# As du, split term and skip term moved and TensorE ordered by pairs of units, with dt*x*B of 3 states per phase on GpSimd and of 3 on ScalarE in token-major form

## The diff under test

- The u = du*B of states 3, 6 and 9 (5, 9 and 13 before) is made on GpSimd.
- The u of states 7, 10 and 13 is made in token-major form: TensorE transposes B and du once per phase, ScalarE copies them to SBUF and scales eight 128x128 tiles of du by a column of B, and TensorE transposes the eight tiles back into the PSUM banks where VectorE scans them. VectorE has ten products per phase in place of thirteen.
- du = dt*x of phases 1 to 3 and the last subtraction of the split of B go from VectorE to GpSimd.
- D_skip*x is added by TensorE as a product with diag(D_skip); the ScalarE pass and the GpSimd addition for it are gone.
- TensorE adds y by halves, two units per pair of units, behind the spreading ahead. The slots of the steps between units are set anew. C's ring has 10 rows in place of 12.

```diff
@@ -62,9 +62,10 @@
     NG = NT // TPG
     NPH = NL * NSEQ
     GU = 4
-    CR = NS - 4
-    POOLED = (5, 9, 13)
-    SPREAD = [n for n in range(NS) if n not in POOLED]
+    CR = NS - 6
+    POOLED = (3, 6, 9)
+    TURNED = (7, 10, 13)
+    SPREAD = [n for n in range(NS) if n not in POOLED + TURNED]
     NU = len(SPREAD)
     NQ = NS // GU
...
         o3 = o2 + 4 * CAP
         pool_u = [big[:, CR + i, :] for i in range(len(POOLED))]
+        token_u = [big[:, CR + len(POOLED) + i, :].rearrange("p (c d) -> p c d", d=D) for i in range(2)]
+        duT = big[:, CR + len(POOLED) + 2, :].rearrange("p (c d) -> p c d", d=D)
         hid = [flat[:, o3 + i * FC * CAP:o3 + (i + 1) * FC * CAP].rearrange("p (f c) -> p f c", f=FC) for i in range(2)]
         picked = [a_ring[:, 2 * k:2 * k + 2, :].rearrange("p a b -> p (a b)").rearrange("p (j d) -> p j d", d=D)
                   for k in range(TOPK)]
...
             return NU * p + sum(1 for m in SPREAD if m <= n)
 
+        def turned_before(p, n):
+
+            return len(TURNED) * p + TURNED.index(n)
+
+        def spread_to(u):
+
+            p, n = divmod(u, NS)
+            return (NS - len(POOLED)) * p + sum(1 for m in range(n + 1) if m not in POOLED)
+
         def pooled_before(p, n):
...
@@ -278,16 +294,16 @@
         HID_RING, OUT_RING = 2, 2
 
 
-        Y_LAG = 3
-        SKIP_UNIT = 2
-        PE_POST = (7, 7, 10, 10)
-        PE_PREP = (18, 19, 22, 23)
-        ACT_POST = (4, 6, 8)
-        ACT_PREP = (12, 13, 15)
-        DVE_POST = (7, 8)
-        DVE_PREP = (11, 12, 14)
-        PE_ROUTER = (21, 31, 31)
-        ACT_ROUTER = (14, 14)
+        PE_POST = ((1, 1), (1, 1), (2, 1), (2, 1))
+        PE_PREP = ((4, 0), (4, 0), (4, 1), (4, 1))
+        PE_TURN = ((6, 0), (7, 1))
+        ACT_POST = (5, 7, 9)
+        ACT_PREP = (12, 14, 14, 15)
+        DVE_POST = (7, 7)
+        DVE_PREP = (10, 12)
+        POOL_PREP = (11, 12)
+        PE_ROUTER = ((5, 1), (7, 1), (7, 1))
+        ACT_ROUTER = (15, 15)
         DVE_ROUTER = (12, 12)
...
             v.iota(iota_cap[:, :], [[CAP, NE]], 0, 0, allow_small_or_imprecise_dtypes=True).then_inc(consts_ready, 1)
 
-            def add_skip(p):
-
-                pool.wait_ge(skip_ready, p + 1)
-                pool.wait_ge(g_ready, H_RING + NS * p + SKIP_UNIT + 1)
-                slot_ = g_ring[:, SKIP_UNIT % GU, :]
-                v.tensor_tensor(slot_, slot_, bc[:, :], ALU.add).then_inc(skip_added, 1)
+            def last_part(p):
+                pool.wait_ge(split_second, p + 1)
+                pool.wait_ge(g_ready, H_RING + NS * (p - 1) + POOL_PREP[0] + 1)
+                v.tensor_tensor(split[p % 2][64:96, 0:HALF], rest[64:96, 0:HALF], part[64:96, 0:HALF], ALU.subtract)\
+                    .then_inc(split_ready, 1)
+                pool.wait_ge(split_ready, 2 * (p + 1))
+
+            def input_step(p):
+
+                pool.wait_ge(dt_sum, p + 1)
+                v.tensor_tensor(du[:, p % 2, :], dt[:, p % 2, :], h_in(p), ALU.mult).then_inc(dt_ready, 1)
 
             pool.sem_inc(g_ready, H_RING)
             for p in range(NPH):
@@ -470,8 +491,10 @@
                     product(n)
                     if n + 3 in POOLED:
                         step_product(POOLED.index(n + 3))
-                    if n == SKIP_UNIT + 1:
-                        add_skip(p)
+                    if p + 1 < NPH and n == POOL_PREP[0]:
+                        last_part(p + 1)
+                    if p + 1 < NPH and n == POOL_PREP[1]:
+                        input_step(p + 1)
...
                 if p > 0:
-                    act.wait_ge(skip_added, p)
+                    act.wait_ge(c_stored, 32 * p)
                 v.activation(bc[:, 0:HALF], bc_banks(p), ACT.Identity, bias=bbc[:, l:l + 1]).then_inc(bc_ready, 1)
                 v.activation(split[p % 2][:, 0:HALF], bc_banks(p)[0:96, :], ACT.Identity, bias=bbc[0:96, l:l + 1])\
                     .then_inc(bc_ready, 1)
@@ -589,15 +617,32 @@
                 v.activation(part[64:96, 0:HALF], rest[64:96, 0:HALF], ACT.Copy).then_inc(split_second, 1)
                 v.activation(split[p % 2][32:64, 0:HALF], rest[32:64, 0:HALF], ACT.Copy).then_inc(split_ready, 1)
 
-            def skip(p):
-
-                act.wait_ge(c_stored, 32 * (p + 1))
-                act.wait_ge(split_ready, 2 * (p + 1))
-                v.activation(bc[:, :], h_in(p), ACT.Copy, scale=cols[:, 1, p // NSEQ:p // NSEQ + 1])\
-                    .then_inc(skip_ready, 1)
+            def copy_btok(p):
+                act.wait_ge(btok_psum, p + 1)
+                v.activation(btok[:, p % 2, :, :].rearrange("p c n -> p (c n)"),
+                             two_banks(p)[:, 0:TPG * NSPLIT * NS], ACT.Copy).then_inc(btok_ready, 1)
+
+            def copy_duT(p):
+                act.wait_ge(duT_psum, p + 1)
+                act.wait_ge(zeroed, 16 * 2)
+                v.activation(duT[:, :, :].rearrange("p c d -> p (c d)"), two_banks(p), ACT.Copy).then_inc(duT_ready, 1)
+
+            def weigh_by_b(p, n):
+
+                k = turned_before(p, n)
+                act.wait_ge(duT_ready, p + 1)
+                act.wait_ge(btok_ready, p + 1)
+                if k >= 2:
+                    p2, i2 = divmod(k - 2, len(TURNED))
+                    act.wait_ge(b_ready, spread_to(NS * p2 + TURNED[i2]))
+                for c in range(NSPLIT * TPG):
+                    h, q = divmod(c, TPG)
+                    last = v.activation(token_u[k % 2][:, c, :], duT[:, c, :], ACT.Copy,
+                                        scale=btok[:, p % 2, q, NS * h + n:NS * h + n + 1])
+                last.then_inc(token_u_ready, 1)
 
             def gelu(p, h=None):
-                act.wait_ge(y_ready, p + 1)
+                act.wait_ge(y_added, G_RING + NS * (p + 1))
                 v.activation(part_of(work[:, 0, :], h), part_of(two_banks(p), h), ACT.Gelu).then_inc(gelu_done, 1)
                 if h != 0:
                     v.preload_act_table_set("natural_log_exp_and_others")
@@ -637,9 +682,9 @@
             log_part(0)
             for g in range(NG - 2, NG):
                 copy_hT(g)
+            copy_btok(0)
             for p in range(NPH):
-                skip(p)
-                act.wait_ge(dt_ready, p + 1)
+                act.wait_ge(dt_sum, p + 1)
                 pieces = {}
                 if p > 0:
                     for n, piece in zip(ACT_POST, (gelu, centre, root)):
@@ -648,7 +693,7 @@
                     pieces.setdefault(ACT_ROUTER[0], []).append(lambda: [deviation(g) for g in range(NG // 2)])
                     pieces.setdefault(ACT_ROUTER[1], []).append(lambda: [copy_z2T(g) for g in range(NG // 2)])
                 if p + 1 < NPH:
-                    for n, piece in zip(ACT_PREP, (b_and_c, second_part, softplus_parts)):
+                    for n, piece in zip(ACT_PREP, (b_and_c, second_part, softplus_parts, copy_btok)):
                         pieces.setdefault(n, []).append(lambda piece=piece: piece(p + 1))
                 for n in range(NS):
                     u = NS * p + n
@@ -658,6 +703,10 @@
...
                         a_ = bank(2 * (n % 2), 2)
                     v.activation(a_, dt[:, p % 2, :], ACT.Exp, scale=negA[:, p // NSEQ, n:n + 1]).then_inc(a_ready, 1)
+                    if n == 4:
+                        copy_duT(p)
+                    if n in TURNED:
+                        weigh_by_b(p, n)
                     for piece in pieces.get(n, []):
...
                 dve.wait_ge(relu_done, p + 1)
                 dve.wait_ge(dt_parts, p + 1)
-                own.link(v.tensor_tensor(dt[:, p % 2, :], work[:, 0, :], work[:, 1, :], ALU.add))
-                v.tensor_tensor(du[:, p % 2, :], dt[:, p % 2, :], h_in(p), ALU.mult).then_inc(dt_ready, 1)
+                v.tensor_tensor(dt[:, p % 2, :], work[:, 0, :], work[:, 1, :], ALU.add)\
+                    .then_inc(dt_sum, 1)
+                if p == 0:
+                    dve.wait_ge(dt_sum, 1)
+                    v.tensor_tensor(du[:, p, :], dt[:, p, :], h_in(p), ALU.mult).then_inc(dt_ready, 1)
 
             first_rest(0)
             second_rest(0)
@@ -954,12 +1006,12 @@
                     pieces.setdefault(DVE_ROUTER[0], []).append(lambda: [decoded(g) for g in range(NG // 2)])
                     pieces.setdefault(DVE_ROUTER[1], []).append(lambda: [normalise(g) for g in range(NG // 2)])
                 if p + 1 < NPH:
-                    for n, piece in zip(DVE_PREP, (first_rest, second_rest, step_size)):
+                    for n, piece in zip(DVE_PREP, (first_rest, step_size)):
                         pieces.setdefault(n, []).append(lambda piece=piece: piece(p + 1))
                 for n0 in range(0, NS, 2):
                     for n in range(n0, n0 + 2):
                         if n in SPREAD:
-                            dve.wait_ge(b_ready, products_to(NS * p + n))
+                            dve.wait_ge(b_ready, spread_to(NS * p + n))
```

(128 more changed lines are left out.)

## What the kernel has to compute

```python
for i in range(2):                       # layers
    A = -jnp.exp(A_log[i])
    Bm = h_in @ W_B[i] + b_B[i]          # (batch, token, 16)
    Cm = h_in @ W_C[i] + b_C[i]
    dt = jax.nn.softplus(h_in @ W_dt[i] + b_dt[i])
    a = jnp.exp(dt[..., None] * A)       # (batch, token, 128, 16)
    u = (dt * h_in)[..., None] * Bm[:, :, None, :]
    _, h = jax.lax.associative_scan(_combine, (a, u), axis=1)   # h_t = a_t h_(t-1) + u_t
    y = jnp.einsum('bln,bldn->bld', Cm, h) + D_skip[i] * h_in
    y = jax.nn.gelu(y, approximate=False) @ W_mix[i] + b_mix[i]
    y = layernorm(y) * ln_g[i] + ln_b[i]
    h_in = h_in + y
```

## Where the time went without the edit

| | before |
|---|---|
| time, median of 3 runs | 483.92 us (480.78 to 484.55) |
| the profiled execution's own time | 483.07 us |
| span of the profiled execution | 481.3 us |
| TensorE matmul busy | 318.6 us (66%) |
| VectorE busy | 344.0 us (71%) |
| ScalarE busy | 184.6 us (38%) |
| GpSimd busy | 307.0 us (64%) |

### Its profile

The page is one execution under the profiler, slowest core; times in us unless marked ns, Lnnn a source line. Parts: engine busy times, 40 slices in busy tenths (PEclk is TensorE's granted clock), DMA queues, the critical chain, the costliest instruction groups (busy, mean ns, idle before and its releaser), DMA issues.

```text
span 481.3 us, 4113 instructions
## 1 busy us (share of the span) xinstructions
PE 318.6 (66%) x1128; PEld 169.5 (35%) x1128; DVE 344.0 (71%) x611; ACT 184.6 (38%) x240; POOL 307.0 (64%) x204
## 2 busy tenths in 40 slices
PE   0299543788489686797858976784400899999900
PEld 0155211233124232232322423342400588778700
DVE  6677769899999999999999899679660122231115
ACT  1024583348328383383832832044110232333102
POOL 5769505999469895798947987325775044554432
PEclk9999875799889997998967989789555699999975
DMA  4503569907963079820797200020111143443035
GB/s 97 100 11 150 248 146 307 373 13 209 310 235 87 0 183 287 283 87 0 185 313 254 90 0 0 0 88 29 56 41 44 33 124 90 122 123 96 17 108 160
DMA packets 41465, 61.36 MB, mean 127 GB/s; under 512 B 7730, under 2 KB 17515, under 8 KB 41190
## 3 DMA queue, kind: packets, MB, share of 16 engines
q1 hardware_dynamic: 38630, 56.58, 38.5%
q0 software_dynamic: 2816, 4.57, 3.3%
HBM read 51.30 MB, written 11.08 MB: 130 GB/s over the span
## 4 chain that ended last, share of the span: by engine, by line
DVE 36%; PE 22%; issue 18%; POOL 7%; DMA 7%; ACT 6%; SPq 1%; DVEq 0%; POOLq 0%; PEldq 0%; ACTq 0%
PE ps L1044 21%; DVE h_ring L976 19%; DVE ps L963 5%; POOL x_rows L485 4%; DMA big<-in_W 3%; POOL big L421 2%; ACT a_ring L660 2%; DVE tok L785 1%; DVE h_ring L1031 1%; DMA a_ring<-y_tok 1%; DVE split L829 1%; ACT ps L660 1%; ACT L603 1%; DVE ps L835 1%; DVE du L937 1%
## 5 line engine op out<-in xcount | busy, mean ns | idle before, releaser
L461 POOL TENSOR_TENSOR g_ring<-h_ring,big 128x1024 f32<-128x1024 f32 x64 | 153.7, 2414 | 73.0 <-DVE h_ring L976 47.2
L1044 PE MATMUL ps<-g_ring,ident 128*128 128x512 f32 x256 | 138.6, 674 | 0.9 <-POOL g_ring L461 0.6
L976 DVE TENSOR_TENSOR_SCAN h_ring<-a_ring,ps 128x1024 f32<-128x1024 f32 x52 | 116.9, 2274 | 7.2 <-issue 6.8
L1044 PE MATMUL ps<-split,sel 96*128 96x512 bf16 (+1 forms) x136 | 47.0, 413 | 64.4 <-DVE h_ring L976 60.7
L1044 PE MATMUL ps<-big 128*128 128x128 f32 (+1 forms) x448 | 76.3, 328 | 3.5 <-DMA big<-in_W 1.3
L1044 PEld LDWEIGHTS ps<-g_ring,ident 128*128 128x128 f32 x256 | 55.0, 217 | 58.8 <-issue 51.9
L497 POOL DMA_INDIRECT y_tok<-big,dest_i x40 | 38.9, 972 | 54.2 <-DVE big L1014 43.5
L660 ACT ACTIVATE a_ring<-dt,negA 128x1024 f32<-128x1024 f32 x52 | 56.9, 1138 | 33.4 <-DVE du L937 21.7
L1044 PEld LDWEIGHTS ps<-big 128*128 128x128 f32 x448 | 60.2, 195 | 17.1 <-issue 6.3
L963 DVE TENSOR_TENSOR ps<-du,ps 128x1024 f32<-128x1024 f32 x52 | 62.0, 1213 | 1.7 <-PE ps L1044 1.5
L681 ACT ACTIVATE big<-ps,b_sb 128x640 f32<-128x640 f32 x32 | 25.4, 795 | 75.5 <-PE ps L1044 75.5
(11 more groups left out here) (167 smaller groups left out, 354.3 us busy)
## 6 DMA issues: line engine op xcount, KB each, us to landing
big<-c_dram SPq DMA_DIRECT2D x64, 512.0 KB, 8.9
big<-b_dram SPq DMA_DIRECT2D x24, 256.0 KB, 8.9
big<-in_W SPq DMA_DIRECT2D x16, 256.0 KB, 3.2
x_rows<-big SPq DMA_DIRECT2D x1, 2600.0 KB, 9.6
big<-x_rows SPq DMA_DIRECT2D x8, 325.0 KB, 3.2
y_tok<-big SPq DMA_DIRECT2D x1, 2048.0 KB, 14.0
a_ring<-y_tok SPq DMA_DIRECT2D x8, 256.0 KB, 4.7
out<-h_ring SPq DMA_DIRECT2D x4, 256.0 KB, 2.5
```

The costliest lines, as they stand in the source:

```text
L461: v.tensor_tensor(g_ring[:, n % GU, :], h_ring[:, n % GU, :], big[:, u % CR, :], ALU.mult)\
L976: v.tensor_tensor_scan(h_ring[:, n % GU, :], a_, u_, 0.0, ALU.mult, ALU.add).then_inc(scanned, 1)
L1044: return v.matmul(out_ap, lhsT, rhs, start=start, stop=stop)
```

## A guess before measuring

The prediction took VectorE to bound the kernel from about 71 to 305 us. Gross gain 28 us less 25 us of new waits, front and tail about unchanged, left 3 to 4 us: 480 us, range 469 to 491.

## Measured

Run time went up by 2.4%.

The changed kernel took 494.31 us (median of 4 runs, 492.48 to 496.85) against 482.96 us before (4 runs, 480.78 to 484.55): 1.0242 times as long, 95% interval 1.0171 to 1.0312. The forecast was 480 us with 469 to 491 as the range, so the time lies above it.

A forecast was written before the change was run, and what follows sets the result against it.

The forecast's parts named there:

- What VectorE loses: VectorE: three products fewer per phase (13.4 us in four phases), du and second rest in three (14.4); gross gain 28 us.
- The wait ahead of scan 7 for the scaled and transposed tiles: VectorE, state 7: a tiles, scalings and transposes take 6.6 us against two scans of 4.45; 2 us, four times 8.
- The wait for the root behind scan 7: VectorE's normed step: at least three passes of 1.1 us, about 4.5 with the variance product queued; 13 us in three phases.
- The wait for the spreading of unit 11: VectorE, product 11: state 10 has no product to hide the spreading; about 0.9 us, four times 3.6.
- TensorE at 51, GpSimd at 50 us a phase, so nothing more is likely to be won.: Engine loads per phase after the change: against 51 us for VectorE, so little further gain was expected.
- The sum: Whole kernel: gross gain 28 us less new waits of 25 us, a net gain of about 3 to 4 us.
- The part behind the last scan: Kernel's tail: claimed to stay about as it is, like the front.
- The strongest way to slower: TensorE's waits for scaled tiles hold up next spreads by 3 us per phase, 492 us; slower by over 1% given 0.24.

## Afterwards

### Why the prediction was wrong

The changed kernel took 494.3 us against 483.0 before, 2.4% more; forecast were 480 us, with 491 as the upper end. (A unit is one state; scan 7 and product 11 are VectorE's scan of state 7 and its product for state 11. Token-major units are those of states 7, 10 and 13.) The main cause: the token-major units put ScalarE, TensorE and VectorE, each working in program order, into one chain with no slack, and the waits cost more than the work taken off VectorE. Taking the token-major part out, with all the rest of the change kept, gave 480.6 us. Keeping it and only moving ScalarE's scalings two slots earlier gave 482.1 us, with the same work on every engine. TensorE's new order by pairs has no part in it: with the old order, unit by unit, the kernel took 493.5 us. The rest of the change suffered from the same kind of wait: without the token-major part VectorE had 14.6 us less of du and subtraction to do, but its idle time in the four phases was 19.7 us in place of 11.1, and the gain was 2.3 us.

- **What VectorE loses: 28 us gross. Right.** Products gave 14.0 us, du 9.8 and the subtraction of the split 4.8, 28.6 together. Its busy time fell by less, from 344.0 to 318.4 us, above all because the sum dt, which stayed, grew from 4.8 to 8.8 us in all: in the new timing it stood behind a GpSimd product (see the last section). Without the token-major part it did not grow.
- **The wait ahead of scan 7 for the scaled and transposed tiles: 2 us in each phase, 8 in all. Right.** It was 1.51 us four times, 6.0 us, and it went when the scalings were moved up.
- **The wait for the root behind scan 7: about 4.5 us in three phases. Right in size**, 4.17 us three times. Without the token-major part it was still 3.29 us: it is mostly the slot of the root, behind an a tile that needs the banks of scan 7. ScalarE was ready 0.80 us before the variance product came from TensorE, which is the queue of transposes and halves of y that the forecast named.
- **The wait for the spreading of unit 11: 0.9 us in each phase, 3.6 in all. This is the step that failed.** It was 2.02, 4.39, 4.82 and 1.65 us, 12.9 us in all. The forecast priced little more than the spreading itself, as if TensorE were free for it. In its program order stand, between the end of scan 8 (which frees the banks of unit 10) and that spreading, eight transposes, half a y and the projection of the next phase: 1.97 + 1.91 + 2.58 us, in the second phase, at a granted clock of 0.50 for most of it, behind 4.45 us in which TensorE was idle. At the full clock, in the first phase (granted clock 1.00), the same list took 4.1 us in all and the wait was 2.02 us, so the list alone makes more than double the forecast, and the lower clock doubles that again. Without the token-major part the wait was 2.15 and 2.60 us in the second and third phase; the transposes for unit 10 were gone, the projection still stood there. With the projection moved into that idle stretch the wait was 0.70 us in the second and third phase, and the kernel took 490.5 us.
- **Not counted at all:** 2.42 us ahead of product 8 in the first phase, 1.27 us for the softplus in three phases, dt's growth of 1.33 us in each of the three, and 2.89 us for the decoding in the fourth; 13.1 us together. All four were absent without the token-major part. On the other side 9.9 us of the waits of before went, 6.8 us of them ahead of the last scan.
- **The sum.** In the four phases VectorE's idle time went from 11.1 to 41.7 us (without the 0.8 us ahead of the first product) and its work fell by 24.2; the phases together grew by 6.4 us (246.5 to 252.9). The part behind the last scan grew from 164.1 to 170.3 us in the profiled executions, and that up to the first product by 1.2 us; the forecast had put both at nothing. Behind the last scan VectorE waits 6.13 us for the logits, work that before fell into an idle stretch of 6.83 us ahead of the last scan, so this belongs with the fourth phase, which got 1.8 us shorter. Without the token-major part it waited 4.86 us there, so most of this wait comes with the rest of the change.
- **"TensorE at 51, GpSimd at 50 us a phase, so nothing more is likely to be won." Half right, and no limit.** In the second phase after, TensorE was busy 50.2 us of 64.1, GpSimd 48.0, VectorE 52.6. With three moves (scalings earlier, projection earlier, normed step and root moved) the same work took 59.1 us in that phase and the kernel 473.6 us, 2.2% below the kernel before. The loads leave room; the order of the work did not.
- **The strongest way to slower was named**: TensorE's waits hold up the next spreads by 3 us in each phase, 492 us. The place and the size are close to what happened (the excess at unit 11 was 12.9 - 3.6 = 9.3 us over four phases, 2.3 us each); being slower by over 1% was given 0.24. The reason named is half of it: with the scaled tiles made two slots earlier unit 11 still waited 3.81 and 3.48 us, since there TensorE stands for the banks of scan 8. The rival could have been priced from the program order in the diff: TensorE's list from the end of scan 8 to the end of the spreading (1.1 + 1.0 + 1.9 + 0.6 us at the full clock, by the durations after) is 4.6 us against 2.2 us for scan 9, a wait of 2.4 us and not of 0.9, and more at the lower clock.

The page "PSUM — Partial Sum Buffer" of the Trainium skill, section "Engine vs sequencer instructions", says that the queues of ScalarE, VectorE and GpSimd are strict FIFO and that matmuls start and complete in program order. The trace agrees: the eight scalings for unit 7, whose inputs were there, sat behind an a tile that began only after 2.29 us of waiting for scan 4.

Left open is how much of the time behind the scans is due to the change. It varied between 166.8 and 170.7 us in the profiled executions of kernels whose code there is the same, and the granted clock of one 20 us stretch of it was 0.60 in the shortest and 0.50 in the longest of these two.

### What to carry to other kernels

Before moving work off the busiest engine, list for each in-order engine what stands between the event that releases it and the event that the busiest engine needs next, and add that up; the price of the last operation alone is no estimate of the wait. Put work whose inputs are ready ahead of work that waits for a buffer, even several slots ahead: here that one move gave back 12 us. Then look at the slots again one at a time, since a step moved off one wait can start the next: with the normed and residual steps behind scan 8 the wait for the root was gone, but the projection came later and product 11 waited 3.74 us again.

### What the runs showed of the hardware

An addition or product of two float32 SBUF tiles on VectorE takes 1.2 us for 128x1024 when GpSimd is not at work and waits out a GpSimd product that is already running. Before, GpSimd's product ran to 186.35, and the du product that started at 184.18 took 3.25 us; the same product took 1.22 us in front of the first phase. GpSimd's timeline before:

```profile
183.17 3.18 POOL L461 TENSOR_TENSOR g_ring<-h_ring,big 128x1024 f32<-128x1024 f32 x1 [2.13 <-DVE h_ring L976]
```

After the change, with du on GpSimd, it is the sum dt that starts behind a GpSimd product. The timeline of GpSimd after, second phase:

```profile
182.45 2.36 POOL L482 TENSOR_TENSOR g_ring<-h_ring,big 128x1024 f32<-128x1024 f32 x1
185.97 2.35 POOL L472 TENSOR_TENSOR du<-dt,hT 128x1024 f32<-128x1024 f32 x1 [1.16 <-DVE dt L985]
```

That product ends at 184.81; dt starts at 183.36 and ends at 185.89, 1.2 us after 184.7. So 2 of the 3.25 us of du were a wait, and so are 1.33 of the 2.53 us of dt. It was not the move of du by itself that put dt there. In the kernel without the token-major part du is on GpSimd as well, but dt (first line, VectorE) starts 0.31 us ahead of GpSimd's product and takes 1.19 us, and the product is the one that takes longer, 3.09 us in place of 2.36:

```profile
176.19 1.19 DVE L982 TENSOR_TENSOR dt<-work 128x1024 f32<-128x1024 f32 x1
176.50 3.09 POOL L482 TENSOR_TENSOR g_ring<-h_ring,big 128x1024 f32<-128x1024 f32 x1 [0.93 <-DVE h_ring L1027]
```

Whichever of the two began first ran undisturbed. Scans and products with one operand in PSUM showed none of this: 2.27 and 1.22 us throughout. The Trainium skill, page "SBUF — State Buffer", section "SBUF: two separate sides", says that VectorE with two SBUF inputs and GpSimd share one pair of ports under an exclusive lock held for the whole instruction; these durations agree.
